# Leaving missing neighbours out of a gather by an index bound, with VectorE clearing the buffers

**Profiler page.** One profiled execution on the slowest core, in us unless ns is written; L12 is line 12 of the kernel. 1 busy time (PEld: TensorE's weight loads), 2 busy tenths in 40 slices (PEclk: granted clock), 3 DMA queues, 4 the chain that ended last, 5 costly groups with the idle time before them and its releaser, 6 DMA issues.

```text
span 2423.5 us, 47541 instructions
## 1 busy us (share of the span) xinstructions
PE 1344.3 (55%) x17749; PEld 1111.0 (46%) x17749; DVE 1665.0 (69%) x4752; ACT 1040.4 (43%) x2065; POOL 1654.8 (68%) x1677
## 2 busy tenths in 40 slices
PE   0110046855766446845767445845667446764777
PEld 0010034744655434734656434734546335643665
DVE  7443368956896578956897578956898488954463
ACT  1420035533565245533475245533475244633373
POOL 4777777777787777777787777877787777772000
PEclk9975567866887667867878667867878757876788
DMA  4743343234323343234323443235313442231000
GB/s 142 163 79 69 60 76 66 58 68 97 78 41 78 74 81 65 55 68 96 77 41 70 82 81 67 53 68 96 77 42 67 82 72 58 44 59 30 1 3 10
DMA packets 104220, 163.11 MB, mean 67 GB/s; under 512 B 28571, under 2 KB 70181, under 8 KB 103973
## 3 DMA queue, kind: packets, MB, share of 16 engines
q0 software_dynamic: 51200, 104.96, 25.7%
q1 hardware_dynamic: 52772, 54.87, 7.3%
HBM read 151.33 MB, written 8.39 MB: 66 GB/s over the span
## 4 chain that ended last, share of the span: by engine, by line
POOL 68%; issue 22%; PE 4%; DVE 2%; ACT 2%; DMA 1%; SPq 1%; POOLq 0%; ACTq 0%; DVEq 0%
POOL gathered L418 67%; PE ps_acc L1127 2%; ACT edges L858 1%; PE ps_acc L1132 1%; POOL idle L410 1%; PE ps_acc L1087 1%; SPq L345 0%; DMA adj_in<-in_adj_dram 0%; DVE cols L625 0%; DVE cols L614 0%; ACT cols L912 0%; PE ps_x L1013 0%; DVE agg L541 0%; DVE edges L575 0%; DMA gathered<-h_table,index 0%
## 5 line engine op out<-in xcount | busy, mean ns | idle before, releaser
L418 POOL DMA_INDIRECT gathered<-h_table,index x1600 | 1639.2, 1025 | 519.3 <-issue 468.1
L1127 PE MATMUL ps_acc<-part,edges 128*128 128x66 bf16 (+1 forms) x9216 | 828.9, 225 | 137.9 <-DVE edges L573 110.8
L541 DVE TENSOR_REDUCE agg<-gathered 128x128 f32<-128x3200 f32 x64 | 359.4, 5616 | 416.5 <-DMA gathered<-h_table,index 416.5
L1132 PE MATMUL ps_acc<-npart,mask 128*128 128x129 bf16 (+1 forms) x6144 | 623.6, 212 | 0.4 <-issue 0.4
L1127 PEld LDWEIGHTS ps_acc<-part,edges 128*128 128x128 bf16 x9216 | 529.4, 99 | 176.0 <-DVE edges L573 88.9
L912 ACT ACTIVATE cols<-ps_acc,e 128x33 f32<-128x33 f32 (+1 forms) x768 | 195.9, 369 | 602.2 <-PE ps_acc L1132 569.4
L1132 PEld LDWEIGHTS ps_acc<-npart,mask 128*128 128x128 bf16 x6144 | 435.4, 100 | 35.8 <-issue 0.5
L573 DVE TENSOR_TENSOR edges<-edges,mask 128x1024 bf16<-128x1024 bf16 x352 | 223.5, 687 | 32.9 <-ACT edges L858 32.9
L858 ACT ACTIVATE edges<-ps_s,s_steep 128x1024 bf16<-128x1024 f32 x192 | 207.3, 1203 | 0.0
L1001 PE MATMUL ps_small<-quad_bits,mask_next 128*128 128x32 bf16 x512 | 23.6, 181 | 297.5 <-DVE top_int L524 290.0
L1013 PE MATMUL ps_x<-ident,h 128*128 128x128 f32 x256 | 81.6, 402 | 183.7 <-ACT h L816 182.5
(11 more groups left out here) (124 smaller groups left out, 1857.9 us busy)
## 6 DMA issues: line engine op xcount, KB each, us to landing
adj_in<-in_adj_dram SPq DMA_DIRECT2D x64, 512.0 KB
gathered<-h_table,index POOLq DMA_INDIRECT x1600
edges<-in_x_dram SPq DMA_DIRECT2D x8, 512.0 KB, 6.0
h_table<-edges SPq DMA_DIRECT2D x8, 512.0 KB, 3.2
x_next<-in_x_dram SPq DMA_DIRECT2D x8, 512.0 KB, 5.7
h<-h_table SPq DMA_DIRECT2D x8, 512.0 KB, 4.2
out_dram<-xc SPq DMA_DIRECT2D x16, 256.0 KB
w_sb<-in_L_gnn_W_dram SPq DMA_DIRECT2D x1, 128.0 KB
```

Source lines behind the costliest of these rows:

```text
L418: nc.gpsimd.indirect_dma_start(out=gathered[:, t % SLOTS, k * C:(k + 1) * C], out_offset=None, in_=rows, in_offset=bass.IndirectOffsetOnAx ...
L541: nc.vector.tensor_reduce(agg[:, t, :], gathered[:, t % SLOTS, :].rearrange("p (k c) -> p c k", k=S), AX.X, ALU.max).then_inc(gather_free, 1)
L1127: nc.tensor.matmul(acc[:, g * 2 * D1:(g + 1) * 2 * D1], edges[:, g0 + g, j, t * P:(t + 1) * P], part[:, k, at:at + 2 * D1], start=(j == g ...
L1132: ins = nc.tensor.matmul(acc_v[:, :, 1, :], mask[:, j, t * P:(t + 1) * P], npart[:, k, at:at + HG * D1].rearrange("p (h d) -> p h d", h=HG ...
```

**Starting point.**

- median of three runs: 2430.01 us (2427.81 to 2430.51)
- span of the profiled execution: 2423.5 us
- GpSimd (POOL) busy: 1654.8 us, 68%
- VectorE (DVE) busy: 1665.0 us, 69%
- TensorE (PE) matmul busy: 1344.3 us, 55%
- ScalarE (ACT) busy: 1040.4 us, 43%
- packets of the gathers' DMA queue: 51,200, 104.96 MB, 25.7% of the DMA engines' time

**Task.**

```python
h = jnp.maximum(_layernorm(x, axis=-1), 0.0)
mask = A != 0                                   # A: (8, 1024, 1024)
scores = jnp.where(mask, -jnp.arange(N), -inf)
vals, idx = jax.lax.top_k(scores, 25)           # the 25 lowest-numbered neighbours
valid = vals > -inf
feats = jnp.where(valid[..., None], h[idx], -inf)
agg = feats.max(axis=2)
agg = jnp.where((degree <= 25)[..., None], jnp.maximum(agg, 0.0), agg)
x = x + jax.nn.relu(concat([h, agg]) @ W0 + b0)
# then three attention layers over the same adjacency, each
# x = x + layer(jnp.maximum(_layernorm(x), 0.0), adj)
```

**Change tried.** Each indirect DMA is given a bound, the number of the last real row of its graph, and does nothing for an index above it. The places left in a list still hold the number of the zero row, which is above the bound, so nothing is fetched there. VectorE clears all three buffers at the start, and clears a buffer after each maximum, before it frees it. Since the bound is a constant of each graph, GpSimd's loop over the graphs is written out.

```diff
                     nc.gpsimd.indirect_dma_start(
                         out=gathered[:, t % SLOTS, k * C:(k + 1) * C], out_offset=None, in_=rows,
                         in_offset=bass.IndirectOffsetOnAxis(ap=index[:, t, k:k + 1], axis=0),
+                        bounds_check=b * ROWS + N - 1, oob_is_err=False,
                     ).then_inc(gather_done[t % SLOTS], 16)
...
-            with pool.Fori(1, B) as b:
+            for b in range(1, B):
                 for t in range(T):
                     gather(b, t, table)
...
                 dve.wait_ge(gather_done[t % SLOTS], b * (16 * S * of_slot) + 16 * S * (t // SLOTS + 1))
-                nc.vector.tensor_reduce(agg[:, t, :], gathered[:, t % SLOTS, :].rearrange("p (k c) -> p c k", k=S),
-                                        AX.X, ALU.max).then_inc(gather_free, 1)
+                step(nc.vector.tensor_reduce(agg[:, t, :], gathered[:, t % SLOTS, :].rearrange("p (k c) -> p c k", k=S),
+                                             AX.X, ALU.max))
+                step.settle()
+                nc.vector.memset(gathered[:, t % SLOTS, :], 0.0).then_inc(gather_free, 1)
...
-            nc.vector.memset(first_row[:, :], float(N)).then_inc(gather_free, 2)
-            step(nc.vector.memset(ones[:, :], 1.0))
+            step(nc.vector.memset(first_row[:, :], float(N)))
+            for k in range(SLOTS):
+                step(nc.vector.memset(gathered[:, k, :], 0.0))
+            step.settle()
+            nc.vector.memset(ones[:, :], 1.0).then_inc(gather_free, 2)
```

**Predicted.** GpSimd's 1600 successive gathers, unchanged in length, were taken to set the pace, with VectorE's waiting covering 64 clears. Up to 5.5 us at the start and 3 us at the end gave 2430 + 8 = 2438 us, range 2260 to 2530.

**After the run.** The edit cost 6.4% of the run time.

The changed kernel took 2585.27 us (median; 2582.44 to 2586.99) against 2429.98 us: ratio 1.064, interval 1.063 to 1.066, about 155 us slower. The profiled execution spans 2580.6 us, 157 us more than before.

The account below looks back on a forecast made before the run.

Parts of the forecast that it names:

- the 3 us at the end: Kernel's end: one clear stands between the last maximum and TensorE, adding 3 us.
- That GpSimd sets the pace and DMA traffic doesn't: Whole kernel: 1600 successive gathers, 1639.2 us busy, set the pace; no DMA transfer ends a wait of GpSimd.
- That a gather keeps its length: GpSimd's gathers: the 944 ns median for 128 indices was taken as unchanged, with the instructions staying 1600.
- a rival, of 80 us: GpSimd's gathers: comparing with the bound makes each 50 ns longer, 80 us in all, 2518 us; no chance of its own.
- The rival in the other direction: GpSimd's gathers: rows left out cost nothing, each loses up to 0.3 us, about 2200 to 2280 us; faster 0.33.
- That VectorE's waiting takes the clears in: VectorE beside the attention: 64 clears of about 2.7 us, 175 us, fit in its 416.5 us of waiting for gathers.
- The start: Kernel's start: three clears, 8 us, ahead of statistics that waited 2.6 us for their load: up to 5.5 us later.

**Why the prediction was wrong.**

I had predicted 2438 us, 8 us slower, with 2260 to 2530 as the range. It is 155 us slower: the size was wrong and the range too low. That the direction came out was mostly luck: of the terms that I had added up, only the 3 us at the end are among the 155.

**The main cause** is on GpSimd, whose 1600 gathers, one after another, set the pace. Each got 53 ns longer by having a bound (median 944 to 997 ns, 85 us), and the gathers held up by VectorE's instructions took 65 us more: 76 us at the clears that have a two-input instruction of VectorE right behind them, 11 less at all other places. With the bound and no clears after the maxima the kernel took 2529.8 us (100 us above before), with those clears and no bound 2500.4 us (70 us above); singly they add to 170 us, together they cost 155.

**That GpSimd sets the pace and DMA traffic doesn't** was right. A third of the traffic went away (104.96 to 70.81 MB) and no wait got shorter for it. With a bound that leaves nothing out (104.96 MB) the kernel took 2532.1 us, with one that leaves nearly all out (0.93 MB) 2521.1 us, neither under the 2430 of before.

**That a gather keeps its length** is the first step that failed. I had read 944 ns as the time of 128 indices and taken it for the same with a bound, and added nothing for it; 50 ns more for the comparison stood there only as a rival, of 80 us. That rival came out in size: 997 ns whether no row, a third or nearly all rows were left out. The runs show that the bound's presence is the price. It isn't the MOVE of 29 ns that stands on GpSimd's sequencer ahead of every gather: with the bound 0 there is no MOVE in the trace, and the gather takes 997 ns too. The MOVEs went with some 5 us of idle time for all 1600 gathers (519.3 to 524.8 us); the 53 ns lie in the instruction itself. What it does in them wasn't looked into. The rival in the other direction, a gather that gets shorter with each row left out, is refuted by the same runs.

**That VectorE's waiting takes the clears in** is the second. It is true of VectorE, which still waited 363.5 us for gathers. The size was low: I had reckoned 2.7 us for each clear, 175 us in all, and the rows have 2725 ns, but 0.73 us of idle time stands ahead of each, which makes 221 us. The row of the smaller clear had a pause too (0.16 us ahead of 128x1008), and I left it out. What failed above all is that I asked only whether VectorE had the time, and not what its instructions do to GpSimd while they run. The trace of before had it: 129 us of gathers above their median, up to 4787 ns long, and every one that was over 0.3 us above it had a TENSOR_TENSOR of VectorE beside it. One of them, from the kernel before:

```profile
690.51 4.90 DVE L573 TENSOR_TENSOR edges<-edges,mask 128x1024 bf16<-128x1024 bf16 x8
691.45 4.79 POOL L418 DMA_INDIRECT gathered<-h_table,index  x1 [0.30 <-issue]
```

With the clears 28 gathers were 2.1 to 3.7 us above the median, each beside a clear that has a TENSOR_TENSOR with two operands from SBUF, the on-chip memory, directly behind it; beside the 35 clears with something else behind them none was over 0.12 us above. With VectorE made to wait for the end of each clear, the same 64 clears held up no gather and the kernel took 2520.6 us in place of 2585.3; with a reduction of about the same length (2770 ns) in the clear's place no gather was held up there either, and it took 2511.1 us.

The reading that fits these runs, and is inferred from them: the two-input instruction takes hold of what GpSimd needs as soon as it is handed over, and where a clear runs ahead of it, which reads nothing from SBUF, it holds it through the clear. The held-up gather ended about 1.1 us after the clear where the two-input instruction was short (0.36 us) and 1.4 us after where it was longer (about 0.6 us): in both cases some 0.86 us after that instruction's end, as if it could only then do its work. With the clears and no bound the same distance is 0.81 us: such a gather is held some 0.13 us into its 0.94, and the bound's price lies in its work behind that point. In that kernel 22 of the 28 began 0.22 to 0.33 us ahead of the clear's start and were held up even so: the hold begins before the clear's row does, in the pause ahead of it. That the hold is on reads, and that a reduction ahead prevents it because it reads itself, isn't shown: the reduction differs from the clear in its writes and in the pause ahead of it (0.03 us in place of 0.73) too, and no run separated these.

The Trainium skill, page "SBUF — State Buffer", section "Who interferes with whom", says that VectorE and GpSimd share a port pair under an exclusive lock, that an instruction of VectorE with two SBUF inputs contends with one of GpSimd that reads SBUF, and that one with a single input outside the modes that use two ports doesn't. This case agrees for the clear and for the reduction by themselves (0.99 to 1.00 us gathers beside both). The same section says, of VectorE's modes that use two ports, that whoever issues first has the pair for the whole instruction, and that issue order decides who blocks. Here, in the changed kernel, a gather that began 1.9 us ahead of the TENSOR_TENSOR's own start (at 1037.38, against 1039.29) lost, so the measurement sets the start of the hold earlier than the start that the profile shows; when the TENSOR_TENSOR was issued, no row tells.

**The start** was counted with up to 5.5 us for three clears ahead of VectorE's first statistics, and cost nothing. The statistics did begin later, and by 7.5 us, since the pauses ahead of the clears count too (12.56 us, not 5.02), but the first gather began at 31.3, not at 31.5: between them stands ScalarE, which began to normalise the first graph only behind its cast of the third tile of the adjacency, at 23.83 us before and at 23.51 after. I had followed VectorE's delay without asking what else the table waited for.

**The end** was right: 3 us for the one clear ahead of TensorE, and the time from the last gather's start to the end went from 220.8 to 223.8 us.

**What to carry to other kernels.**

On GpSimd as the pacing engine, count what an option adds to each instruction before what it saves in traffic: 53 ns on 1600 gathers were 85 us, and the third of the bytes that went away was worth nothing. And before work is moved to an engine "with time to spare", look at what that engine's instructions do to its neighbour's: compare the median of the pacing instruction with its mean, and see in the timeline what runs beside the long ones. A wait behind a clear can be cheaper than letting the next two-input instruction queue behind it (65 us here). And count as held up whatever the pacing engine runs, not its main instruction alone.

**What the runs showed of the hardware that I had not expected.**

- An indirect DMA with a bound takes 997 ns in place of 944 for 128 indices, with no row, a third of the rows or nearly all left out, and with or without a MOVE ahead of it; a row left out saves its bytes (104.96 MB to 70.81 and 0.93) but no packet of the queue's count (51,200 with and without a bound).
- A memset of VectorE alone doesn't hold up a gather (at most 0.12 us beside 35 of them); with a two-input TENSOR_TENSOR queued behind the memset, the gather beside it ends only 0.86 us after that TENSOR_TENSOR (28 of 28), and with a TENSOR_REDUCE in the memset's place it isn't held up (none of 64).
- A memset of 128x3200 f32 shows 2.73 us in its row and takes more: three of them with no wait between stand 3.34 us apart, with 0.61 to 0.62 us of idle time ahead of each. Behind a maximum the pause is 0.73 us, where a TENSOR_REDUCE behind the same wait has 0.03.
- A run of eight TENSOR_TENSOR (4.89 us) holds up a GpSimd TENSOR_TENSOR on single elements too: 4.74 us in place of 0.18.
